# The exponential of a tile as two operations, one for each PSUM bank

## The chip, the cores and the metric

The kernel runs on one core of a Trainium2 chip. The core has a matrix engine (TensorE; PE in the profile, with its weight loads as PEld), a vector engine (VectorE, DVE), a scalar engine (ScalarE, ACT), GpSimd (POOL) and a queue that issues DMAs (SyncE, SP). The engines run streams of their own and meet only at semaphores. The metric is the device time of one execution in microseconds; lower is better.

## The reference

Input `x` is 8 x 750 x 128. Three stages follow each other:

```
h = batch_norm(relu(conv5(x)))                      # 8 x 746 x 128
h = h + softmax(q k^T) xn        with xn = layernorm(h), one head
h = h + sparse_attention(y)      with y = layernorm(h) + depthwise conv of it
   8 heads of 16 channels; for each query: logits = q k^T * scale
   idx = top_k(logits, 16); softmax over these 16 keys alone; weighted sum of v
   output = concat(heads) @ wo^T + wo_b
```

The third stage is most of the work: 8 batches x 8 heads x 746 x 746 logits, and the 16 largest of each row.

## The kernel before

Queries go in tiles of 128 rows: 6 tiles per head, 48 per batch, 384 in all (`n` counts them). For each tile these steps run:

- **scores** (TensorE): 128 queries x 746 keys as two products of 373 columns, into `pair[n % 2]`, a PSUM pair of two banks.
- **top 16** (VectorE): `MAX8` gives the first eight (`top_a`, line 1055), `MATCH_REPLACE8` takes them out (`rest`, line 1061), `MAX8` gives the next eight (`top_b`, line 1068).
- **shift** (GpSimd, lines 548 and 550) splits the row maximum in two bf16 parts; `rows` on TensorE turns them, ScalarE copies them as two more rows into `stack` (line 941), for each two tiles once.
- **penalty** (ScalarE, line 890): `pen` = relu(16th largest - score), which is zero for the 16 kept keys.
- **masked** (TensorE): the scores again, keys on the partitions this time, minus the row maximum and minus a huge multiple of `pen`. Six blocks of 128 keys, two products each, go into `pair[2]`: blocks 0 to 2 into its first bank, 3 to 5 into its second.
- **weights** (ScalarE, line 881): exp of `pair[2]`, both banks in one operation of 768 columns, into `wT`. It counts `s_wT` up by one.
- **products** (TensorE): for every four tiles, `wT` times the values, 48 small products.

There is one `pair[2]`. So `masked` of a tile waits for the exponential of the tile before, and the exponential waits for all twelve products of its own tile (`s_st`).

Two tiles make a period; a stretch of PERIODS written out by hand (`period` on each engine) gives every engine the same order. TensorE's order in one period, with `n` even: scores(n), masked(n-2), a job F, some filling products (`warm`), scores(n+1), masked(n-1), perhaps the late job, perhaps products, `rows`, `warm`, further jobs (G, F, G). ScalarE's: penalty(n-1), weights(n-2), copies of jobs, weights(n-1), penalty(n), the copy of the rows (line 941), further copies. VectorE's: first_eight(0), early operations, without_them(0), first_eight(1), second_eight(0), without_them(1), late operations, second_eight(1). The "jobs" are the pieces of the first two stages for the next batch and of the output projection of the last one; they go into the two banks of `pair[3]` and are copied out by ScalarE.

In the trace all matrix products have line 577 and all transposes line 623, so they are told apart by tiles: `pair<-stack 96*128` is scores, `pair<-stack 98*128` and `pair<-neg_big,pen` alternate in masked, `pair<-ident_bf,shift` is `rows`, `pair<-wT,v_aug` is products, `pair<-W_cols,wo_cols` is filling.

Of the kernel before, what the change touches and what calls it, by code (L numbers as in the profile page):

```python
# [6 lines left out]
P = 128  # L7
# [3 lines left out]
ACT = mybir.ActivationFunctionType  # L11
# [31 lines left out]
GROUP = 4  # L43
# [58 lines left out]
def audio_tower_kernel(nc: bass.Bass, x, tok_W, tok_b, tok_gamma, tok_beta, attn_Wq, attn_bq, attn_Wk, attn_bk,  # L102
# [31 lines left out]
    with ExitStack() as ctx:  # L134
        def sb(name, shape, dt=F32):
            return ctx.enter_context(nc.sbuf_tensor(name, shape, dt))

        def sem(name):
            return ctx.enter_context(nc.semaphore(name))


        pair = [ctx.enter_context(nc.psum_tensor(f"pair{i}", [P, 2, 512], F32)) for i in range(4)]
# [75 lines left out]
        wT = sb("wT", [P, 2, NT, GROUP, P])  # L218
# [62 lines left out]
        s_rowc = sem("shift_row_in_stack")  # L281
        s_pen = sem("penalty_ready")
        s_st = sem("masked_scoresT")
        s_wT = sem("weightsT_ready")
        s_pv = sem("head_output")
        s_o = sem("head_output_in_sbuf")
        s_oinv = sem("o_inverse")
# [287 lines left out]
        def _(pe):  # L575
            def mm(o, l, r, start=True, stop=True):
                return nc.tensor.matmul(o, lhsT=l, rhs=r, start=start, stop=stop, skip_group_check=True)  # L577
# [134 lines left out]
            def masked(i, n):  # L712
                s, u = i % 2, (i // NT) % 2
                pe.wait_ge(s_rowc, n // 2 + 1)
                pe.wait_ge(s_pen, n + 1)
                if n:
                    pe.wait_ge(s_wT, n)
                for k in range(NT):
                    keys = slice(P * k, P * (k + 1))
                    dst = pair[2][:, k // 3, P * (k % 3):P * (k % 3 + 1)]  # L720
                    mm(dst, stack[0:RQ + 2, u, 1, keys], stack[0:RQ + 2, u, 0, P * (i % NT):P * (i % NT + 1)],
                       True, False)
                    last = mm(dst, pen[:, s, keys], neg_big[:], False, True)
                last.then_inc(s_st, 1)

            def rows(n):

                if n:
                    pe.wait_ge(s_wT, n)
                pe.wait_ge(s_shift, n // 2 + 1)  # L730
                for s in range(2):
                    last = mm(pair[2][0:RQ + 2, s, 3 * P:4 * P], shift[:, s, :], ident_bf[:])
                last.then_inc(s_row, 1)

            def products(g, number):
                pe.wait_ge(s_wT, GROUP * number + GROUP)
                if number:
                    pe.wait_ge(s_o, number)
                for k in range(NT):
                    for m in range(GROUP):  # L740
                        h = (GROUP * g + m) // NT % HEADS
                        last = mm(pair[3][LANE * m:LANE * (m + 1), 1, 3 * P:4 * P], v_aug[:, k, DA * h:DA * h + LANE],
                                  wT[:, g % 2, k, m, :], k == 0, k == NT - 1)
                last.then_inc(s_pv, 1)

            def period(b, j, front, before):
# [7 lines left out]
                if masks is not None:  # L754
                    masked(masks, m)
# [5 lines left out]
                if masks is not None:  # L761
                    masked(masks + 1, m + 1)
# [3 lines left out]
                if g is not None:  # L766
                    earlier = JOBS.get((before[0], before[1] + 1, "G", before[2]))
                    if earlier is not None:
                        pe.wait_ge(s_drain, earlier.number + 1)
                    if g % GROUPS == 0:  # L770
                        pe.wait_ge(s_v, number // GROUPS + 1)
                    products(g, number)
                warm(b, j, front, WARM_ROWS, ALONE_ROWS)
                if i is not None:
                    rows(n)
# [9 lines left out]
        def _(act):  # L785
# [91 lines left out]
            def weights(b, i, n):  # L877
                act.wait_ge(s_st, n + 1)
                if n % GROUP == 0 and n >= 2 * GROUP:
                    act.wait_ge(s_pv, n // GROUP - 1)  # L880
                nc.scalar.activation(wT[:, (i // GROUP) % 2, :, i % GROUP, :].rearrange("p (f k) q -> p f k q", f=2),  # L881
                                     pair[2][:, :, 0:3 * P].rearrange("p f (k q) -> p f k q", q=P),
                                     ACT.Exp).then_inc(s_wT, 1)

            def penalty(b, i, n):
                s = i % 2
# [28 lines left out]
            def period(b, j, front, before):  # L915
# [4 lines left out]
                if masks is not None:  # L920
                    penalty(b, masks + 1, m + 1)
                    weights(b, masks, m)
# [13 lines left out]
                if masks is not None:  # L936
                    weights(b, masks + 1, m + 1)
# [180 lines left out]
```

## Time and profile before

| | us |
|---|---|
| median of 3 runs (lowest, highest) | 1348.47 (1347.75, 1348.65) |
| the profiled execution's own time | 1346.88 |
| its span, first to last instruction | 1344.8 |
| DVE busy in the span | 1162.6 |
| PE busy | 1132.7 |
| ACT busy | 977.5 |

The span begins with the first stage of all batches and the front stages of the first batch, some 155 us in which VectorE does little; from then on it works on tiles almost without a gap, to the end of the tiles at about 1325 us. One batch takes about 148.4 us. A row of the trace gives the start, the duration, the engine, the line, the operation with its tiles, the count, and in brackets the idle time before it with what ended it. Instructions that follow each other on one engine overlap in the trace: the time from start to start is shorter than the duration.

### The profile page before, as it was taken

What the parts mean: (1) busy time and instruction counts of PE and PEld (TensorE: products, weight loads), DVE (VectorE), ACT (ScalarE), POOL (GpSimd) and SP (SyncE); (2) the same over time, 40 slices, a digit from 0 to 9 for tenths busy, and PEclk for the clock granted to TensorE, in tenths of its full rate; (3) what the DMA queues carried; (4) which work ended last, traced back from release to release, by engine and by line L of the source; (5) the groups of instructions that cost most, each with busy time, mean ns of one, the idle gap of its engine ahead of it and who ended that gap; (6) DMA issues with size and microseconds to landing.
All of it is one profiled execution on the core that took longest, in us unless ns stands there. A gap on an engine that the chain in (4) does not pass through costs nothing. (4 is left out here: it accounts for less than half of the span.)

```text
span 1344.8 us, 34922 instructions
## 1 busy us (share of the span) xinstructions
PE 1132.7 (84%) x13233; PEld 841.1 (63%) x13233; DVE 1162.6 (86%) x1982; ACT 977.5 (73%) x1653; POOL 250.7 (19%) x619
## 2 busy tenths in 40 slices
PE   6965698889888889889888898889888988888885
PEld 4634466566666666566666666566666666666664
DVE  0123599999999999999999999999999999999994
ACT  2134488778877788778877888778877887767764
POOL 0002301221123111321023111321122102311101
PEclk9978799999999999999999999999999999989998
DMA  2100100010011001010011000100001001100100
GB/s 72 45 0 1 53 20 19 14 51 20 20 31 51 14 19 31 31 39 14 18 31 54 19 15 27 42 31 20 17 25 54 20 20 30 46 20 19 31 19 12
DMA packets 36763, 37.52 MB, mean 28 GB/s; under 512 B 5048, under 2 KB 36472, under 8 KB 36600
## 3 DMA queue, kind: packets, MB, share of 16 engines
q1 hardware_dynamic: 36600, 35.31, 8.5%
q8 instruction: 106, 1.74, 0.5%
q14 instruction: 57, 0.47, 0.1%
HBM read 22.80 MB, written 12.49 MB: 26 GB/s over the span
## 5 line engine op out<-in xcount | busy, mean ns | idle before, releaser
L577 PE MATMUL pair<-stack 98*128 98x128 bf16 (+1 forms) x3072 | 475.8, 248 | 107.3 <-ACT wT L881 54.0
L577 PEld LDWEIGHTS pair<-stack 98*128 98x128 bf16 (+1 forms) x3072 | 273.1, 98 | 294.8 <-issue 138.7
L890 ACT ACTIVATE pen<-pair,top_b 128x746 bf16<-128x746 f32 x384 | 339.7, 885 | 142.8 <-DVE top_b L1068 139.3
L1055 DVE MAX8 top_a<-pair 128x8 f32<-128x746 f32 x384 | 357.4, 931 | 24.0 <-PE pair L577 23.6
L881 ACT ACTIVATE wT<-pair 128x768 f32<-128x768 f32 x384 | 310.8, 809 | 82.7 <-PE pair L577 82.4
L1068 DVE MAX8 top_b<-rest 128x8 f32<-128x746 f32 x384 | 356.1, 927 | 7.9 <-issue 0.4
L1061 DVE MATCH_REPLACE8 rest<-top_a,pair 128x746 f32<-128x746 f32 x384 | 354.8, 924 | 0.9 <-issue 0.9
L577 PE MATMUL pair<-neg_big,pen 128*128 128x128 bf16 x2304 | 312.1, 221 | 0.0
L577 PEld LDWEIGHTS pair<-neg_big,pen 128*128 128x128 bf16 x2304 | 226.8, 98 | 4.2
L548 POOL CAST shift<-top_a 128x2 bf16<-128x2 f32 x192 | 37.2, 194 | 797.4 <-DVE top_a L1055 617.8
L577 PE MATMUL pair<-W_cols,wo_cols 128*128 128x128 f32 x984 | 163.3, 292 | 1.0
L577 PE MATMUL pair<-wT,v_aug 128*32 128x128 f32 x4608 | 148.6, 278 | 0.9 <-ACT wT L881 0.9
L577 PEld LDWEIGHTS pair<-W_cols,wo_cols 128*128 128x128 f32 x984 | 130.8, 195 | 4.0 <-ACT qT L833 2.2
L577 PEld LDWEIGHTS pair<-wT,v_aug 128*32 128x32 f32 x4608 | 122.2, 111 | 12.2 <-ACT wT L881 1.1
L577 PE MATMUL pair<-ident_bf,shift 128*98 128x128 bf16 x384 | 58.2, 234 | 37.8 <-POOL shift L550 33.4
L577 PE MATMUL pair<-kT,qT 128*128 128x373 f32 x192 | 81.2, 509 | 0.0
L941 ACT ACTIVATE stack<-pair 2x256 bf16<-2x256 f32 x192 | 72.4, 377 | 8.0 <-PE pair L577 3.3
L577 PEld LDWEIGHTS pair<-ident_bf,shift 128*98 128x98 bf16 x384 | 33.1, 124 | 71.0 <-issue 52.0
L577 PE MATMUL pair<-xn,probT 128*128 128x128 f32 x576 | 74.4, 279 | 0.6 <-ACT probT L841 0.6
L577 PEld LDWEIGHTS pair<-xn,probT 128*128 128x128 f32 x576 | 68.5, 192 | 2.1 <-ACT probT L841 0.9
L960 DVE BATCH_NORM_STATS2 stats<-hT x16 | 8.0, 540 | 66.4 <-ACT hT L798 66.4
L1015 DVE TENSOR_REDUCE neg_max<-att_sc 128x1 f32<-128x746 f32 x48 | 43.8, 913 | 15.1 <-ACT att_sc L839 15.1
(115 smaller groups left out, 1110.9 us busy)
## 6 DMA issues: line engine op xcount, KB each, us to landing
qk_parts<-parts SPq DMA_DIRECT2D x48, 192.0 KB, 1.9
stack<-qk_parts SPq DMA_DIRECT2D x128, 72.0 KB
stack<-qk_parts SPq DMA_DIRECT2D x128, 48.0 KB
stack<-qk_parts SPq DMA_DIRECT2D x128, 24.0 KB
x_sb<-in_x_dram SPq DMA_DIRECT2D x8, 375.0 KB
out_dram<-res SPq DMA_DIRECT2D x8, 320.0 KB
out_dram<-res SPq DMA_DIRECT2D x8, 53.0 KB
W_rows<-in_L_tok_W_dram SPq DMA_DIRECT2D x1, 320.0 KB, 3.1
```

The lines of the kernel that those rows point to most:

```text
L548: apart(nc.gpsimd.tensor_copy(shift[:, :, RQ:RQ + 1], top_a[:, :, 0:1])).then_inc(s_shift1, 1)
L577: return nc.tensor.matmul(o, lhsT=l, rhs=r, start=start, stop=stop, skip_group_check=True)
L881: nc.scalar.activation(wT[:, (i // GROUP) % 2, :, i % GROUP, :].rearrange("p (f k) q -> p f k q", f=2), pair[2][:, :, 0:3 * P].rearrange(" ...
L890: nc.scalar.activation(halves(pen[:, s, 0:N]), pair[s][:, :, 0:H2], ACT.Relu, bias=top_b[:, s, 7:8], scale=-1.0).then_inc(s_pen, 1)
L941: nc.scalar.activation(stack[RQ:RQ + 2, (i // NT) % 2, 0, P * (i % NT):P * (i % NT + 2)].rearrange("p (s q) -> p s q", s=2), pair[2][RQ:RQ ...
L960: nc.vector.bn_stats(stats[:, 2 * p + u, f, :], hT[:, 2 * p + u, H2 * f:H2 * (f + 1)]).then_inc(s_bst, 1)
L1015: nc.vector.tensor_reduce(neg_max[:], att_sc[:], AX.X, ALU.max, negate=True).then_inc(s_nmax, 1)
L1055: apart(nc.vector.max(top_a[:, s, :], pair[s][:, :, 0:H2])).then_inc(s_ta, 1)
L1061: apart(nc.vector.match_replace(halves(rest[:, s, :]), top_a[:, s, :], pair[s][:, :, 0:H2], -3.0e38)).then_inc(s_rest, 1)
L1068: apart(nc.vector.max(top_b[:, s, :], rest[:, s, :])).then_inc(s_tb, 1)
```

## The change

The exponential of a tile becomes two operations of 384 columns, one for each bank of `pair[2]`, and each counts `s_wT` up by one. `masked` of the next tile, which waited for the whole exponential before its first product, now waits for the first half before block 0 and for the second half before block 3. `rows` and `products` wait for the same work as before, at doubled counts. The start of the exponential is as it was: both halves come behind all twelve products of their tile.

```
@@ masked(i, n)
-                if n:
-                    pe.wait_ge(s_wT, n)
                 for k in range(NT):
+                    if n and k % 3 == 0:
+                        pe.wait_ge(s_wT, 2 * n - 1 + k // 3)
@@ rows(n)
-                    pe.wait_ge(s_wT, n)
+                    pe.wait_ge(s_wT, 2 * n)
@@ products(g, number)
-                pe.wait_ge(s_wT, GROUP * number + GROUP)
+                pe.wait_ge(s_wT, 2 * (GROUP * number + GROUP))
@@ weights(b, i, n)
-                nc.scalar.activation(wT[:, (i // GROUP) % 2, :, i % GROUP, :].rearrange("p (f k) q -> p f k q", f=2),
-                                     pair[2][:, :, 0:3 * P].rearrange("p f (k q) -> p f k q", q=P),
-                                     ACT.Exp).then_inc(s_wT, 1)
+                for f in range(2):
+                    nc.scalar.activation(wT[:, (i // GROUP) % 2, 3 * f:3 * f + 3, i % GROUP, :],
+                                         pair[2][:, f, 0:3 * P].rearrange("p (k q) -> p k q", q=P),
+                                         ACT.Exp).then_inc(s_wT, 1)
```

## Rows read from the trace of the kernel before

**Rows 1.** Windows: span, busy us of PE, PEld, DVE, ACT, POOL; clock, DMA, GB/s
```profile
600.00:800.00 200.00, 176.95 (x2175) 133.28 (x2173) 192.64 (x327) 163.61 (x282) 38.76 (x96) 0.99 0.09 26
```
**Rows 2.** Waits of DVE, 180 to 1300 us: total us, times, longest
```profile
DVE top_a L1055 <- PE pair L577: 17.6, 41, 1.7
```
**Rows 3.** Timeline of DVE: waits for the scores, one batch and stragglers
```profile
312.35 0.94 DVE L1055 MAX8 top_a<-pair 128x8 f32<-128x746 f32 x1 [0.37 <-PE pair L577]
324.38 0.94 DVE L1055 MAX8 top_a<-pair 128x8 f32<-128x746 f32 x1 [0.19 <-PE pair L577]
336.73 0.94 DVE L1055 MAX8 top_a<-pair 128x8 f32<-128x746 f32 x1 [0.21 <-PE pair L577]
...
361.18 0.94 DVE L1055 MAX8 top_a<-pair 128x8 f32<-128x746 f32 x1 [0.55 <-PE pair L577]
...
417.98 0.94 DVE L1055 MAX8 top_a<-pair 128x8 f32<-128x746 f32 x1 [0.91 <-PE pair L577]
...
1201.68 0.94 DVE L1055 MAX8 top_a<-pair 128x8 f32<-128x746 f32 x1 [1.65 <-PE pair L577]
```
**Rows 4.** Timeline of PE, 353 to 361 us (some masked products left out)
```profile
353.06 0.28 PE L577 MATMUL pair<-ident_bf,shift 128*98 128x128 bf16 x2 [0.25 <-POOL shift L550]
...
356.07 0.49 PE L577 MATMUL pair<-stack 96*128 96x373 bf16 x2
356.86 0.22 PE L577 MATMUL pair<-stack 98*128 98x128 bf16 x1 [0.30 <-ACT wT L881]
...
357.44 0.22 PE L577 MATMUL pair<-stack 98*128 98x128 bf16 x1
...
357.65 1.52 PE L577 MATMUL pair<-wT,v_aug 128*32 128x128 f32 x48
359.10 0.31 PE L577 MATMUL pair<-ident_bf,shift 128*98 128x128 bf16 x2
359.25 0.85 PE L577 MATMUL pair<-kT,qT 128*128 128x373 f32 x2
359.93 0.83 PE L577 MATMUL pair<-wo_cols,oT 128*128 128x128 f32 x6
360.60 0.54 PE L577 MATMUL pair<-stack 96*128 96x373 bf16 x3
```
**Rows 5.** Timelines of ACT and POOL in the same stretch
```profile
355.90 0.82 ACT L881 ACTIVATE wT<-pair 128x768 f32<-128x768 f32 x1
356.59 0.51 ACT L841 ACTIVATE probT<-pair 128x384 f32<-128x384 f32 x1
356.96 0.51 ACT L839 ACTIVATE att_sc<-pair 128x373 f32<-128x373 f32 x1
357.76 0.81 ACT L881 ACTIVATE wT<-pair 128x768 f32<-128x768 f32 x1 [0.28 <-PE pair L577]
...
358.26 0.20 POOL L550 TENSOR_TENSOR shift<-top_a,shift 128x2 bf16<-128x2 f32 x1
```
**Rows 6.** Groups of ACT by line: busy us, mean ns; idle before and releaser
```profile
L890 ACT ACTIVATE pen<-pair,top_b 128x746 bf16<-128x746 f32 x384 | 339.7, 885 | 142.8 <-DVE top_b L1068 139.3
...
L881 ACT ACTIVATE wT<-pair 128x768 f32<-128x768 f32 x384 | 310.8, 809 | 82.7 <-PE pair L577 82.4
...
L841 ACT ACTIVATE probT<-pair 128x384 f32<-128x384 f32 x96 | 46.9, 495 | 3.1 <-PE pair L623 2.9
```
**Rows 7.** Timeline of PE behind the last tiles
```profile
1327.12 0.22 PE L577 MATMUL pair<-stack 98*128 98x128 bf16 x1 [0.99 <-ACT wT L881]
```
**Rows 8.** Waits of PE, 180 to 1300 us: total us, times, longest
```profile
PE pair L577 <- ACT wT L881: 54.4, 186, 0.9
PE pair L577 <- POOL shift L550: 32.2, 64, 1.5
```
**Rows 9.** Windows around one fall of the granted clock, columns as in the first group
```profile
409.00:412.50 3.50, 1.86 (x17) 1.01 (x16) 3.38 (x5) 1.01 (x3) 2.40 (x3) 1.00 0.00 0
412.50:416.00 3.50, 3.40 (x22) 2.85 (x22) 3.50 (x6) 2.98 (x6) 0.40 (x2) 0.52 0.02 5
```

More of the change, by code:

```diff
@@ L283, in audio_tower_kernel @@
         s_st = sem("masked_scoresT")
-        s_wT = sem("weightsT_ready")
+        s_wT = sem("half_weightsT_ready")
         s_pv = sem("head_output")
```

## The prediction

> **What bounds the kernel now.** I read the busy time by stretches first. In the 200 us from 600 on, VectorE is busy for 192.64, TensorE for 176.95 and ScalarE for 163.61 [rows 1]: VectorE is the bound, and 7.4 us in 200 is all that any change elsewhere can give back there. So the next view is what VectorE waits for. From 180 to 1300 us it waits 41 times for the scores, 17.6 us in total [rows 2]; the rest of its idle time is spread thin. 17.6 us is the ceiling of what this change can bring in that part.
>
> The timeline shows where the 41 waits lie. A batch has six of them: 0.37, 0.19, 0.21, 0.21, 0.55 and 0.55 us (the fourth repeats the third and the sixth the fifth) [rows 3], 2.08 us together. The same six come in six batches, about 148.4 us apart: 36 waits, 12.5 us. Five stragglers make the rest: one of 0.91 at 417.98, two like it (1.03 and 1.24) two and four batches later, and two near 1200, the longer 1.65 [rows 3].
>
> Why are the scores late there? Take the wait of 0.55 at 361.18 and follow TensorE back [rows 4]. The scores at 360.60 come behind an output projection (359.93), a score job of the dense attention (359.25), `rows` (359.10), 48 products (357.65) and the masked products (356.86), each directly on the heels of the one before. The masked products began after 0.30 us of idling for the exponential. Before this TensorE was in step with VectorE: `rows` at 353.06 waited 0.25 for the shift that GpSimd makes of VectorE's result. So in this cycle of two periods (12.4 us) TensorE's chain holds one wait for the exponential, and what is cut from it arrives at VectorE. Over the part TensorE has 186 such waits, 54.4 us, but 64 waits for the shift as well [rows 8]: behind most of them TensorE waits again for VectorE's own work, and nothing is won.
>
> **The change part by part.**
>
> The exponential. At 355.90 the one operation starts, takes 0.82, and the first masked product starts 0.14 after its end, 0.96 after the start [rows 4, 5]. The eleventh product is at 357.44, 0.58 for ten steps, so 0.058 each; twelve end 0.96 + 0.70 = 1.66 after the start of the exponential. After the change the trace has no exponential of 384 columns; the nearest row is the copy of the same 128 x 384 from PSUM, 0.495 mean [rows 6], and the operation behind it starts 0.37 later (356.59 to 356.96) [rows 5]. So the first half ends at 0.50, its masked products start at 0.64 (the scores in front, two steps of some 0.16 from 356.07, are through at 0.49) and are through at 0.64 + 0.35 = 0.99. The second half starts at 0.37, ends at 0.87, and its products start at 1.01 and are through at 1.36. The gain is 1.66 - 1.36 = **0.30 us**. The other bound: if two exponentials don't overlap at all, the second ends at 1.00 and the gain is 0.17. A gain much above 0.30 is excluded by the 0.30 that TensorE idles. I take 0.30, since all neighbouring ACT rows overlap by as much.
>
> ScalarE's extra time. The one operation holds the engine for 0.69 (355.90 to 356.59), the two for 0.74: 0.05 a tile, 19 us over 384 tiles; without overlap 0.30, about 115 us. It is hidden: ScalarE waits 139.3 us for `top_b` before the penalty and 82.4 us for TensorE before the exponential [rows 6], 0.28 of it in the cycle above [rows 5]. What is queued behind the second half are copies of jobs (`probT`, `att_sc`), 0.05 later each, and the products that wait for `probT` come in time even so: it would end at 357.15, and they would start at 357.35 [rows 4, 5]. Where a stretch has no cover, as with the q and k copies of some four periods a batch, it would cost at most 2 x 0.05 a period, 3 us over seven batches; I take nothing, because the waits for `top_b` come again in the next period.
>
> The Trainium skill has a price for this (ScalarE: Activation LUTs, What ACT_TABLE_LOAD costs): an ACTIVATE with immediate operands takes 186 ns + 0.833 ns per column and overlaps the next by about 93 ns. That would make the second start 0.413 later, end at 0.92, and the gain 0.25 where the rows give 0.30; the sum below would be 9.5 us in place of 10.6. It gives 0.826 for the whole exponential where the trace has 0.809, so it is near. The same skill warns to use large tiles since each instruction exposes a bubble (Advanced Engine Details and Errata, The Read-Write Bubble), and on the other side advises breaking up instructions of a ScalarE that isn't saturated but causes bubbles elsewhere (Perfetto Trace Analysis, Optimizing Scalar/DVE Operations); by the waits above this kernel is the second case.
>
> The second wait on TensorE, before block 3. Behind it are three blocks of the tile and then everything to the next scores, for which VectorE waits. In the cycle above it ends at 1.01 when TensorE arrives at 0.99, so it costs 0.02, which is in the sum. Where the exponential was long done it is met on arrival; the present waits of that kind (rows copied, penalty) leave no gap between scores and masked products there [rows 4]. I take nothing; a full weight load in the open at each of the 41 places would be 41 x 0.1 = 4 us at most.
>
> `rows` and `products`: same work, same time, both in front of no new wait. The exponential of the tile itself starts when its masked products end, so 0.30 earlier, and its second half ends 0.25 earlier.
>
> **The sum.** Each of the six waits gives back the smaller of itself and 0.30: 0.30 + 0.19 + 0.21 + 0.21 + 0.30 + 0.30 = 1.51 a batch, 9.1 for six. (The 0.37 at 312.35 has the same wait, somewhat shorter, in its chain.) The three stragglers of about 1 us hold one such wait each: 0.9. The two near 1200: 0.4 together. At the end no engine hides anything: the last masked products wait 0.99 for the exponential [rows 7], and 0.25 is won. Together 10.6 us. Against the profiled execution: 1346.88 - 10.6 = 1336.3; the median of the runs is 1.6 above that execution, so 1348.47 - 10.6 = 1337.9, **1338.0**. With 0.17 in place of 0.30 the six give 1.02, with the rest some 7 us: 1341.5.
>
> **Rivals.**
>
> *Another wait takes its place (no change).* After masked products that come earlier, the next products, the jobs or `rows` may wait for a copy on ScalarE or for the shift. For it: 64 waits for the shift [rows 8]. Against it: in the cycle above the shift ends at 358.46, 0.64 before `rows` [rows 4, 5], and TensorE idles nowhere else between 356.86 and 360.60. It would leave 0 to 2.7 us: 1346 to 1348.5. The same time would come if the half of the exponential released nothing early because TensorE got there late.
>
> *The granted clock (slower).* At 412.5 to 416 the clock falls to 0.52 of full, that is to 1.2 GHz nearly throughout, after a stretch in which TensorE worked 1.86 of 3.5 us; the straggler of 0.91 follows [rows 9, 3]. It came once in two batches, three times in all, at about 1 us each. The change moves TensorE's work in time, so such a fall may come in every batch (4 more, +4 us) or in none (-3 us). It makes the kernel slower only from some 11 further falls on, and over 13 for +2.7 us: about 1351.5 and more. Nothing in the change adds idle time to TensorE as a whole, which speaks against that.
>
> *More than the sum.* If the chain of a cycle holds a further part of a wait (as when the copies also come earlier), the 0.55s shrink by more. Whole removal with no fall of the clock: 17.6 us, 1331.
>
> **How the numbers follow.** A difference of 0.2% (2.7 us) is about what a measurement of this kernel can tell from no change. Forecast (6 to 13.5 us won) 0.60, its own range 1335 to 1342.5. More than that 0.07. A smaller gain, 2.7 to 6 us, as by the smaller bound together with further falls of the clock, 0.09. No change 0.14. Slower, by the clock, 0.10. So faster 0.76, same 0.14, slower 0.10. The range that leaves out no more than 2 in 10 goes from 1332 (most of the larger gain) to 1347.5 (half of no change).
>
> **What would show it.** In the profile after: two ACT groups of 384 columns, or one with 768 of them, near 0.49 us, 0.37 apart; TensorE's idle time before masked products about 0, with short waits (under 0.1) before block 3; VectorE's waits for scores down from 41 to some 15, with 0.25 left of each 0.55; ScalarE's waits for `top_b` shorter. The forecast is wrong if the second half ends more than 1.16 after the first one's start (then no product comes earlier), if the waits of 0.19 to 0.55 stay, or if the windows show the clock at half in more places than before.

## The result and the profile after

The change makes the kernel faster: 1336.03 us median (1333.24 to 1338.76, 4 runs) against 1348.56 us (4 runs); the ratio is 0.9913, 95% interval 0.9901 to 0.9924. The profiled execution took 1335.71 us at a span of 1333.6, so 11.2 us less than the one of before in both. The forecast was 10.6 us less than that execution. By the medians the kernel is 12.5 us faster, and 1336.03 stands near the fast end of the forecast of 1338.0 (1335 to 1342.5); the runs of the changed kernel alone lie 5.5 us apart.

The first view is again what VectorE waits for, from 180 to 1300 us of the changed kernel (total us, times, longest), where [rows 2] had 17.6 us in 41 waits:

```profile
DVE top_a L1056 <- PE pair L577: 6.8, 14, 1.7
```

10.8 us of the 11.2 are here. The timeline of VectorE shows which waits are left: in the batch that [rows 3] shows, two, and three stragglers at other places.

```profile
359.21 0.94 DVE L1056 MAX8 top_a<-pair 128x8 f32<-128x746 f32 x1 [0.23 <-PE pair L577]
371.29 0.94 DVE L1056 MAX8 top_a<-pair 128x8 f32<-128x746 f32 x1 [0.23 <-PE pair L577]
...
449.96 0.94 DVE L1056 MAX8 top_a<-pair 128x8 f32<-128x746 f32 x1 [1.11 <-PE pair L577]
...
856.70 0.94 DVE L1056 MAX8 top_a<-pair 128x8 f32<-128x746 f32 x1 [1.71 <-PE pair L577]
...
1190.96 0.94 DVE L1056 MAX8 top_a<-pair 128x8 f32<-128x746 f32 x1 [1.47 <-PE pair L577]
```

The waits of 0.37, 0.19, 0.21 and 0.21 are gone, each 0.55 is 0.23. Now the same cycle on TensorE, where [rows 4] had the idle 0.30 (some products left out):

```profile
351.42 0.28 PE L577 MATMUL pair<-ident_bf,shift 128*98 128x128 bf16 x2 [0.35 <-POOL shift L550]
...
354.43 0.69 PE L577 MATMUL pair<-stack 96*128 96x373 bf16 x3
354.96 0.22 PE L577 MATMUL pair<-neg_big,pen 128*128 128x128 bf16 x1
...
355.19 0.22 PE L577 MATMUL pair<-neg_big,pen 128*128 128x128 bf16 x1
355.25 0.22 PE L577 MATMUL pair<-stack 98*128 98x128 bf16 x1
355.31 0.22 PE L577 MATMUL pair<-neg_big,pen 128*128 128x128 bf16 x1
...
355.69 1.52 PE L577 MATMUL pair<-wT,v_aug 128*32 128x128 f32 x48
...
358.64 0.54 PE L577 MATMUL pair<-stack 96*128 96x373 bf16 x3
```

and on ScalarE, where [rows 5] had one exponential of 0.82:

```profile
354.26 0.88 ACT L882 ACTIVATE wT<-pair 128x384 f32<-128x384 f32 x2
355.00 0.52 ACT L841 ACTIVATE probT<-pair 128x384 f32<-128x384 f32 x1
355.37 0.53 ACT L839 ACTIVATE att_sc<-pair 128x373 f32<-128x373 f32 x1
355.80 0.87 ACT L882 ACTIVATE wT<-pair 128x384 f32<-128x384 f32 x2
357.10 0.88 ACT L891 ACTIVATE pen<-pair,top_b 128x746 bf16<-128x746 f32 x1 [0.43 <-DVE top_b L1069]
```

The first masked product (the third of the three in the row at 354.43) starts one step of 0.058 before 354.96, so at 354.90, 0.64 after the exponential's start at 354.26. Block 3 (355.25) follows block 2 at the usual step, without a gap: the second half was in time. The products start 355.69 - 354.26 = 1.43 after the exponential's start; before it was 357.65 - 355.90 = 1.75. That is 0.32 won. The two halves together last 0.88, the operation behind them starts after 0.74 where it was 0.69. From `rows` at 351.42 to the scores at 358.64 the trace now has no idle time of TensorE: the 0.23 for which VectorE still waits at 359.21 comes from the length of TensorE's own work, and no wait for the exponential is left in it.

The groups of ScalarE by line (busy us, mean ns, idle before and its releaser) show the price and its cover, against [rows 6]:

```profile
L891 ACT ACTIVATE pen<-pair,top_b 128x746 bf16<-128x746 f32 x384 | 339.9, 885 | 166.8 <-DVE top_b L1069 162.1
...
L882 ACT ACTIVATE wT<-pair 128x384 f32<-128x384 f32 x768 | 336.2, 497 | 42.3 <-PE pair L577 42.2
```

The exponentials are busy 336.2 us in place of 310.8. The wait for TensorE in front of them fell from 82.4 to 42.2 us and the one for `top_b` grew from 139.3 to 162.1: ScalarE still waits some 200 us for others. TensorE's own waits, 180 to 1300 us, against [rows 8]; the first row is of the kernel before, the others of the changed one:

```profile
PE pair L577 <- ACT pen L890: 41.5, 118, 0.9
...
PE pair L577 <- ACT pen L891: 59.3, 160, 0.9
...
PE pair L577 <- POOL shift L550: 57.6, 87, 1.8
...
PE pair L577 <- ACT wT L882: 2.3, 14, 0.2
```

The 54.4 us of waiting for the exponential are 2.3. Most of that idle time did not go, it moved: 25 us to the wait for the shift (32.2 to 57.6) and 18 us to the wait for the penalty (41.5 to 59.3), both of which follow from VectorE's own work. Only what stood in front of a late score came out of the span.

### The profile page after: what moved, and what is told of

It is laid out like the page before. It is cut to its first block and busy times, and to the rows that moved or that the text cites. A ratio compares the mean times of both kernels' runs of the same rounds, so it can differ in the third digit from the quotient of the medians.

```text
span 1333.6 us, 35306 instructions
## 1 busy us (share of the span) xinstructions
PE 1128.4 (85%) x13233; PEld 838.4 (63%) x13233; DVE 1161.9 (87%) x1982; ACT 991.1 (74%) x2037; POOL 250.7 (19%) x619
## 5 line engine op out<-in xcount | busy, mean ns | idle before, releaser
L577 PE MATMUL pair<-stack 98*128 98x128 bf16 (+1 forms) x3072 | 469.6, 248 | 69.3 <-ACT pen L891 62.1
L891 ACT ACTIVATE pen<-pair,top_b 128x746 bf16<-128x746 f32 x384 | 339.9, 885 | 166.8 <-DVE top_b L1069 162.1
L882 ACT ACTIVATE wT<-pair 128x384 f32<-128x384 f32 x768 | 336.2, 497 | 42.3 <-PE pair L577 42.2
L577 PEld LDWEIGHTS pair<-ident_bf,shift 128*98 128x98 bf16 x384 | 32.2, 123 | 95.8 <-ACT wT L882 50.2
```

Of the source, the lines that this page charges most:

```text
L882: nc.scalar.activation(wT[:, (i // GROUP) % 2, 3 * f:3 * f + 3, i % GROUP, :], pair[2][:, f, 0:3 * P].rearrange("p (k q) -> p k q", q=P), ...
L891: nc.scalar.activation(halves(pen[:, s, 0:N]), pair[s][:, :, 0:H2], ACT.Relu, bias=top_b[:, s, 7:8], scale=-1.0).then_inc(s_pen, 1)
```

## The experiments

Two theories stood against each other. A: the gain is the early release of the first half, at those places alone where TensorE's wait for the exponential delayed VectorE. B: it comes from the shorter operations of ScalarE, or from where the clock falls, whatever is released.

**Split, but wait for both halves before block 0.**

```
-                for k in range(NT):
-                    if n and k % 3 == 0:
-                        pe.wait_ge(s_wT, 2 * n - 1 + k // 3)
+                if n:
+                    pe.wait_ge(s_wT, 2 * n)
+                for k in range(NT):
```

> The exponential as two operations as in the changed kernel, but the masked products wait for both halves before block 0. Theory A (the gain is the early release of the first half): no gain. The two operations end some 0.055 us later than the one did, so the six waits of VectorE in a batch grow by about 0.05 each: 1348.5 + 2 = 1350.5 us, ratio about 1.0015. Theory B (the gain comes from the shorter ScalarE operations or from where the clock falls, whatever the release): most of the gain stays, 1337 to 1341.

Measured: 1350.58 us (12 runs, 1347.82 to 1355.47), ratio 1.0029, interval 1.0017 to 1.0042. The split alone costs: the median is as expected, but against the kernel before on the same chip (1347.45) the ratio is above the expected 1.0015. The timeline of TensorE in this kernel has the wait of [rows 4] again, longer:

```profile
357.04 0.22 PE L577 MATMUL pair<-stack 98*128 98x128 bf16 x1 [0.36 <-ACT wT L882]
```

and VectorE's waits, in total against [rows 2] and one by one against [rows 3], are those of the kernel before, most of them 0.05 longer:

```profile
DVE top_a L1056 <- PE pair L577: 22.7, 43, 1.7
...
324.38 0.94 DVE L1056 MAX8 top_a<-pair 128x8 f32<-128x746 f32 x1 [0.25 <-PE pair L577]
336.80 0.94 DVE L1056 MAX8 top_a<-pair 128x8 f32<-128x746 f32 x1 [0.26 <-PE pair L577]
...
361.35 0.94 DVE L1056 MAX8 top_a<-pair 128x8 f32<-128x746 f32 x1 [0.60 <-PE pair L577]
```

The six waits of the six batches grew from 12.3 to 13.6 us, so none of the gain is there; the stragglers, which stand behind falls of the clock, grew from 5.3 to 9.1. The shorter operations of ScalarE, theory B's first half, bring nothing without the early release.

**One exponential, two waits.** The kernel before, with a second wait for the same exponential before block 3.

```
-                if n:
-                    pe.wait_ge(s_wT, n)
                 for k in range(NT):
+                    if n and k % 3 == 0:
+                        pe.wait_ge(s_wT, n)
```

> The exponential stays one operation; masked products have a wait before block 0 and another before block 3, both for the whole of it, so the second is always met. It measures the price of the second wait alone. Theory A: nothing, 1348.5, ratio 0.999 to 1.001, VectorE's waits for scores near 17.6 us as before. Theory B says nothing else. If the second wait keeps the weight load of block 3 from going ahead, up to 0.1 at each of 41 places: 1352.

Measured: 1347.40 us (11 runs), ratio 0.9997, interval 0.9989 to 1.0006. A second wait that is already met costs nothing that shows; VectorE's waits for scores are 18.1 us in 41.

**Only the even tiles split; only the odd tiles split.** The exponential is two operations for `n % 2 == 0` (or `== 1`), and the masked products that follow it have two waits; the other tiles are as before. Only ScalarE's side is shown, shortened; the waits on TensorE are counted to match.

```
+                if n % 2 == 0:      # the other run: == 1
                     for f in range(2):
                         nc.scalar.activation(wT[... 3 * f:3 * f + 3 ...], pair[2][:, f, 0:3 * P] ..., ACT.Exp).then_inc(s_wT, 1)
+                else:
+                    nc.scalar.activation(wT[... all six ...], pair[2][:, :, 0:3 * P] ..., ACT.Exp).then_inc(s_wT, 1)
```

> Only the exponentials of even tiles are two operations; they stand in front of the second masked step of a period. Odd tiles keep one operation and one wait. Theory A: all of TensorE's waits for the exponential that reach VectorE lie in front of the second step, so the whole gain is there: 1335 to 1338, VectorE's waits for scores near 7 us. Theory B (any split helps by its share): half of the gain, about 1342.

> Only the exponentials of odd tiles are two operations; they stand in front of the first masked step of the next period, where TensorE comes late. Theory A: no gain, 1348 to 1349.5, VectorE's waits near 17.6 us. Theory B: half of the gain, about 1342.

Measured: even tiles 1336.68 us (5 runs), ratio 0.9917, interval 0.9905 to 0.9930, the whole gain; odd tiles 1347.76 us (11 runs), ratio 1.0003, interval 0.9994 to 1.0011, none. VectorE's waits, first in the kernel with even tiles split:

```profile
DVE top_a L1066 <- PE pair L581: 8.0, 17, 1.0
```

and in the one with odd tiles split:

```profile
DVE top_a L1066 <- PE pair L581: 15.9, 40, 1.1
...
PE pair L581 <- ACT wT L892: 51.0, 173, 0.3
```

Line 892 is the undivided exponential of the even tiles: with the odd tiles split, all 173 waits of the masked products are still there (the other 13 of the 186 in [rows 8] stand in front of `rows`). Half of the 384 splits bring the whole gain: those in front of the second masked step of a period, where TensorE stands ready. In front of the first step it comes late anyway.

The run with the even tiles split settles the other half of theory B. Its five executions have a mean clock of 0.965 to 0.967, the 29 of the kernel before on the same chip 0.968 to 0.973, and yet they are 11 us faster: the gain does not come from the clock.

**The changed kernel once more**, for its spread.

> The changed kernel as it is, timed in five rounds on this chip, for its level and its spread. Both theories: 1336, ratio about 0.991. In the changed kernel a batch is about 146.5 us long and the falls of the clock come at other places from run to run, so the runs should lie some 3 to 6 us apart, where those of the kernel before lie 3 apart.

Measured: 1337.36 us (5 runs, 1333.80 to 1338.79), ratio 0.9917, interval 0.9904 to 0.9929; the kernel before, beside it, 1346.65 to 1349.71 in 11 runs. The level is 1.4 us above the expected one, the ratio and the spread are as expected. The windows of this execution (span, busy us of PE, PEld, DVE, ACT, POOL; then the granted clock, the DMA share and GB/s) at steps of 146.7 us, one batch:

```profile
558.00:561.40 3.40, 3.32 (x21) 2.97 (x19) 3.31 (x6) 3.20 (x8) 0.40 (x2) 0.50 0.00 0
704.80:708.20 3.40, 2.88 (x25) 2.23 (x24) 3.32 (x5) 3.25 (x9) 0.40 (x2) 1.00 0.03 10
851.60:855.00 3.40, 3.21 (x18) 2.66 (x16) 3.31 (x6) 3.00 (x7) 0.40 (x2) 0.50 0.07 14
998.40:1001.80 3.40, 3.36 (x21) 2.98 (x19) 3.31 (x6) 3.16 (x8) 0.40 (x2) 0.51 0.02 4
1145.10:1148.50 3.40, 3.40 (x22) 3.18 (x22) 3.31 (x6) 3.09 (x8) 0.40 (x2) 0.50 0.03 1
```

The fall of the clock to 1.2 GHz that came in every second batch before [rows 9] comes here in four of these five consecutive ones. In the execution profiled first, of the same kernel, only one of the five has it (0.55 in 852.8 to 856.2), and another fall stands at a different place of a batch (446.6, with the wait of 1.11 behind it). The runs with the higher mean clock are the faster ones: 1333.80 at 0.973, 1338.79 at 0.967.

**The halves start on their own half of the masked products.** On top of the change, `s_st` counts after block 2 and after block 5; the other waits for it, not shown here, stand at doubled counts.

```
-                last.then_inc(s_st, 1)
+                    if k % 3 == 2:
+                        last.then_inc(s_st, 1)
...
-                act.wait_ge(s_st, n + 1)
                 for f in range(2):
+                    act.wait_ge(s_st, 2 * n + 1 + f)
```

> On top of the change: the masked products signal after block 2 and after block 5, so the first half of the exponential starts on blocks 0 to 2 while TensorE still writes blocks 3 to 5. Theory A: where VectorE waited, the exponential's start was set by ScalarE's own order and not by the masked products, so nothing is won there; about 0.3 us twice behind the last tile. 1335 to 1336, ratio to the kernel before 0.991, ScalarE's waits for TensorE before the exponential down from 42 to under 15 us. A rival (the wait of the exponential for all twelve products still costs): VectorE's two waits of 0.23 in a batch vanish, 1332 to 1333.5.

Measured: 1336.09 us (6 runs), ratio 0.9919, interval 0.9907 to 0.9931. That is no difference to the changed kernel beyond the spread of the runs. ScalarE's wait for TensorE before the exponential fell to 8.7 us (39.6 in the changed kernel in the same stretch, 180 to 1300 us), and nothing came of it: the waits of 0.22 in VectorE's timeline stay. So the start of the exponential did not hold up the scores at the places that count.

**More filling products** on top of the change, in the time in which TensorE waits for VectorE.

```
-WARM_ROWS = {0: 3, 4: 6, 8: 1, 32: 4, 36: 3, 40: 4, 44: 3}
+WARM_ROWS = {0: 3, 4: 6, 8: 1, 32: 4, 36: 3, 40: 4, 44: 3, 46: 4}
 WARM_END: 34: 1 -> 34: 4
 ALONE_MID: + 0: 2, 2: 2, 46: 2;  ALONE_ROWS: + 0: 3;  ALONE_END: + 0: 2, 44: 2
```

> On top of the change: more filling products at the places where TensorE idles longest in a batch (before rows in the period of the first normalisation, before the scores in the period of the depthwise convolution) and in the periods of the last head of the last batches. They go to idle time in front of waits that VectorE sets, so they cost nothing by themselves. If the stragglers of VectorE's waits (1.11, 1.71 and 1.47 us in the profile of the changed kernel) are falls of the clock, these falls go and with them 4 us, and the runs lie closer together: 1331 to 1333. If the stragglers have another cause, or the filling delays the chain to the scores: 1336 or more.

Measured: 1333.14 us (4 runs, 1332.26 to 1333.84), ratio 0.9892, interval 0.9878 to 0.9906, 0.14 us above the expected range. Three of the four lie below all five runs of the changed kernel on the same chip, the fourth 0.04 above the lowest of them; with so few runs the interval still touches that of the changed kernel (0.9904 to 0.9929). VectorE's waits and one window:

```profile
DVE top_a L1056 <- PE pair L577: 4.2, 12, 1.7
```
```profile
556.70:560.10 3.40, 2.87 (x25) 2.23 (x24) 3.31 (x6) 3.25 (x9) 0.40 (x2) 1.00 0.03 10
...
1143.80:1147.20 3.40, 3.40 (x12) 2.53 (x12) 2.44 (x4) 2.31 (x6) 0.28 (x2) 0.51 0.18 48
```

Between 180 and 1300 us one fall is left, at 1143.8, with the one wait of 1.7 behind it; the wait near 1190 is gone. The spread is 1.6 us.

**Both together.**

> e6 and e7 together, the candidate for the fastest. The sum of the two: 1330.5 to 1332.5; e6 adds 0 to 0.6 us to e7.

Measured: 1334.35 us (4 runs, 1330.42 to 1335.65), ratio 0.9893, interval 0.9878 to 0.9907: the same as with filling alone, so the earlier start adds nothing that shows. The expected range was missed by 2 us at the median. Which of the two is the faster these runs cannot tell; the filling is what both have in common.

## Why the prediction was right

*VectorE is the bound, and only its 41 waits count.* Right: 10.8 of the 11.2 us are there, and splitting the odd tiles, which leaves the six of a batch there (0.31 for the 0.37, the others as they were), brings nothing.

*0.30 a wait.* Measured 0.32. The first half's release came as worked out (0.64 after the start); the second half did not hold TensorE up at all where 0.02 was allowed. By the price of the Trainium skill (ScalarE: Activation LUTs, What ACT_TABLE_LOAD costs) the two operations would hold ScalarE for an estimated 2 x 0.413 = 0.83; the trace has 0.74, as the copies of the same shape had let expect.

*The six waits.* 9.1 us forecast. They were 12.3 (one of the 0.55s is 0.46, at 522.37, so not all batches are the same) and what is left is 11 times 0.23, 2.5: 9.8 won. The difference is 0.02 at each 0.55, the 0.37, for which 0.30 was taken and which went whole, and the 0.46, which went whole too.

*Stragglers.* 1.3 us forecast, 0.9 of it as one wait for the exponential in each of three; the trace has one in front of the scores for 714.81 (0.30 at 709.99), but none in front of those for 417.98. The sum went from 5.3 to 4.3, near enough, but not in that way: the old ones vanished and others came at other places. That this term came out is luck. All five stand behind falls of the clock, also the two near 1200, which the prediction did not count among the falls (0.51 in 1184.0 to 1187.4, 0.50 in 1194.3 to 1201.1). Here the mechanism of the rival with the clock acted, though not to the size at which it decides.

*The end.* 0.25 forecast. In the timelines VectorE's wait for the output of the last heads fell from 7.24 to 6.78, 0.46. One of the two waits for the exponential behind the last tile fell from 0.99 to 0.67, the other grew from 0.90 to 0.96: 0.26 together, as forecast. The other 0.2 stands earlier: the copy of the rows begins 0.25 after VectorE's last result in the trace of before and 0.06 after it now. Why was not tried.

*ScalarE's 0.05 a tile, hidden; the second wait, free.* Right in the changed kernel. Only the sign that was to show it was wrong: ScalarE's waits for `top_b` were to be shorter and are longer (139.3 to 162.1), as would follow from 40 us less of waiting for TensorE, of which 19 us of extra time use up only half. Where the halves release nothing early, the 0.05 is not hidden: the split with a wait for both costs 0.29% (0.17 to 0.42), 2.3 to 5.7 us, more than the 2 us expected. Its runs go with the clock: the six with a mean clock of 0.973 or more took 1347.82 to 1349.75, the three at 0.967 took 1355.13 to 1355.47.

*The rivals.* "Another wait takes its place" is true for most of the 186 waits, as the waits for the shift and the penalty show, but not for those in front of late scores. The clock rival is real as a spread: the changed kernel's runs lie 5 us apart where those of before lay 3 apart.

## What to carry to other kernels

When one engine is nearly full, list its own waits first and follow each back: of 54 us that TensorE spent waiting for the exponential only some 10 could come out, and half of the splits bring it all. Splitting an operation pays where a reader stands ready for the first part, if the last part is through before the reader needs it; the split itself costs. And after a change of timing, look at the granted clock again: filling that was placed for one rhythm can leave gaps in another.

## What the runs showed of the hardware

Two exponentials of 384 columns from PSUM held ScalarE for 0.74 us where one of 768 held it for 0.69, so splitting costs 0.05 us. Each lasts 0.497 us in the trace, but the next operation starts 0.37 after it: they overlap.

The falls of the clock keep a rhythm against the batch. In the kernel before, with batches of 148.4 us, the stragglers behind them stand at 417.98, 714.81 and 1011.54, 297 us apart. In the second profiled execution of the changed kernel, with batches of 146.7 us, falls come one batch apart (851.6, 998.4, 1145.1); with the even tiles split, and batches of the same length, five stragglers stand one batch apart. So after a small change of the period, falls that came in every second batch came in consecutive ones. But the first profiled execution of the changed kernel met only one of them: the runs of one kernel differ in how many they meet, and why they do was not tried.
